# Shared rows of the deformable layers: an identity product on TensorE in place of additions on VectorE

## The edit

The two shared rows are no longer added by VectorE. Ahead of the last tap of a pair's contraction (k = 8, pairs 1 to 7), TensorE multiplies the two rows that YA holds by a 128x128 identity and accumulates the product into the pair's sums in PSUM: four products a pair (two parts, of 44 and 20 columns, for each of two banks). They wait until the pair before has been copied. ScalarE then copies all ten rows of the pair, not eight. The waits for VectorE's additions are gone, and the statistics of the last chunks move accordingly.

```diff
--- before.py
+++ after.py
@@ -293,7 +293,7 @@
         s_ar = [sem(f"offsets_arranged_{i}_of_four") for i in range(4)]
         s_u, s_nd, s_g = sem("offset_distances_ready"), sem("y_terms_ready"), sem("tent_products_ready")
         s_un, s_se = sem("samples_ready"), sem("samples_copied")
-        s_ct, s_yc, s_yd = sem("rows_contracted"), sem("rows_copied"), sem("shared_rows_added")
+        s_ct, s_yc = sem("rows_contracted"), sem("rows_copied")
         s_am, s_fd, s_fb = sem("reach_ready"), sem("reach_stored"), sem("reach_loaded")
         s_red = sem("chunk_reach_ready")
         s_rw, s_ro, s_rs, s_rp = (sem("far_weights_ready"), sem("far_offsets_spread"), sem("far_samples_ready"),
@@ -832,14 +832,6 @@
                         ins = spread_part(v, c, a, b, i)
                 ins.then_inc(s_zv, 1)
 
-            def add_shared_rows(L, j):
-
-                dve.wait_ge(s_yc, NM * L + j + 1)
-                for s in range(2):
-                    for own, new in row_parts(4 + 2 * (j % 2) + s, s, 0, GR * j - 1, 2):
-                        ins = v.tensor_tensor(own, own, new, ALU.add)
-                ins.then_inc(s_yd, 1)
-
             def far_link(ins, last=False):
 
 
@@ -1001,18 +993,12 @@
                     if n == 0:
                         bound_offsets(L, 3)
                         reach(L, 3)
-                    j = n // 2 - 2
-                    if n % 2 == 0 and j >= 1:
-                        add_shared_rows(L, j)
                 many = far_taps(L)
-                dve.wait_ge(s_yd, (NM - 1) * L + NM - 3)
-                for ch in range(NM - 3):
+                dve.wait_ge(s_yc, NM * L + NM - 1)
+                for ch in range(NM - 2):
                     chunk_stats(YA, ch)
-                for j in (NM - 2, NM - 1):
-                    add_shared_rows(L, j)
-                    dve.wait_ge(s_yd, (NM - 1) * L + j)
-                    chunk_stats(YA, j - 1)
                 dve.wait_ge(s_yc, NM * (L + 1))
+                chunk_stats(YA, NM - 2)
                 link(chunk_stats(YA, NM - 1))
                 far_samples(L, many)
                 channel_stats(vec(f"db{L}"))
@@ -1248,7 +1234,7 @@
 
             def copy_rows(L, j):
 
-                rho = 1 if j == 0 else 2
+                rho = 1 if j == 0 else 0
                 y = GR * j - 1 + rho
                 act.wait_ge(s_ct, NM * L + j + 1)
                 for s in range(2):
@@ -1537,9 +1523,12 @@
                         pe.wait_ge(s_se, UNITS * L + 2 * NU * (j + 1))
                         if j >= 2:
                             pe.wait_ge(s_yc, NM * L + j - 1)
-                        if j >= 3:
-                            pe.wait_ge(s_yd, (NM - 1) * L + j - 2)
                     for k in range(first, end):
+                        if k == K - 1 and j >= 1:
+                            pe.wait_ge(s_yc, NM * L + j)
+                            for s in range(2):
+                                for old, new in row_parts(4 + 2 * (j % 2) + s, s, 0, GR * j - 1, 2):
+                                    t_.matmul(new, con("ident"), old, start=False, stop=False, skip_group_check=True)
                         for r in range(2):
                             for s in range(2):
                                 bank = 4 + 2 * (j % 2) + s
```

## The program it belongs to

```python
def deform_conv(x, w, b, ow, ob):                 # x: 8 images, 16 channels, 64 x 64
    off = conv2d(x, ow, ob).reshape(Bn, K, 2, Hh, Ww)          # K = 9 taps
    cy = iy + dy + off[:, :, 0];  cx = ix + dx + off[:, :, 1]
    samp = four bilinear neighbours of (cy, cx), weighted      # (B, C, K, H, W)
    return jnp.einsum('bckhw,ock->bohw', samp, w.reshape(O, C, K)) + b[None, :, None, None]

h = relu(group_norm1(deform_conv(x, w1, ...), g1, be1)) + x
h = relu(group_norm1(deform_conv(h, w2, ...), g2, be2)) + h
```

## Where the time went without the edit

| what | value |
|---|---|
| median of 3 runs | 721.15 us (720.96 to 722.04) |
| the profiled execution's own time | 719.2 us |
| its span in the trace | 717.1 us |
| VectorE busy | 600.1 us (84%), 853 instructions |
| TensorE busy (matmul) | 568.6 us (79%), 13258 instructions |
| ScalarE busy | 452.2 us (63%), 803 instructions |
| a 64x64 fp32 weight load of the sampling, mean | 136 ns |

### One profiled run, no edit

One profiled execution on the slowest core, in us unless ns is written; L12 is line 12 of the kernel. 1 busy time (PEld: TensorE's weight loads), 2 busy tenths in 40 slices (PEclk: granted clock), 3 DMA queues, 4 the chain that ended last, 5 costly groups with the idle time before them and its releaser, 6 DMA issues.

```text
span 717.1 us, 29386 instructions
## 1 busy us (share of the span) xinstructions
PE 568.6 (79%) x13258; PEld 406.4 (57%) x13258; DVE 600.1 (84%) x853; ACT 452.2 (63%) x803; POOL 217.7 (30%) x386
## 2 busy tenths in 40 slices
PE   2709999999987798888886698769888888659491
PEld 1305887765653576666665465347666666537380
DVE  6998999953439999999998443999999999885866
ACT  2776775233226799999993322669999999251614
POOL 1005000010265475666500027346566550000000
PEclk9959999999999799999999798989999999969796
DMA  5004000000579898888730066979888972000003
GB/s 218 0 1 119 4 4 21 4 4 20 129 227 400 261 309 297 291 280 271 258 132 2 3 172 223 390 238 304 295 287 274 275 259 102 3 1 5 2 5 117
DMA packets 40441, 111.20 MB, mean 155 GB/s; under 512 B 17285, under 2 KB 22085, under 8 KB 32121
## 3 DMA queue, kind: packets, MB, share of 16 engines
q0 software_dynamic: 25152, 87.87, 36.1%
q1 hardware_dynamic: 15160, 21.42, 9.8%
HBM read 92.25 MB, written 19.65 MB: 156 GB/s over the span
## 4 chain that ended last, share of the span: by engine, by line
DVE 51%; PE 40%; issue 4%; ACT 3%; DMA 1%; SPq 0%; DVEq 0%; ACTq 0%
PE psum L1435 12%; DVE arena L820 12%; DVE arena L823 10%; DVE arena L822 10%; PE psum L1489 9%; PE psum L1644 6%; DVE arena L812 5%; PE psum L1523 3%; PE psum L1501 2%; PE psum L1453 2%; PE psum L1654 2%; PE psum L1393 1%; DVE arena L678 1%; PE psum L1547 1%; PE psum L1377 1%
## 5 line engine op out<-in xcount | busy, mean ns | idle before, releaser
L1523 PE MATMUL psum<-arena 64*64 64x297 f32 (+4 forms) x4512 | 219.7, 339 | 46.5 <-DVE arena L823 43.8
L1523 PEld LDWEIGHTS psum<-arena 64*64 64x64 f32 x4512 | 166.4, 136 | 107.0 <-DVE arena L823 53.4
L1740 POOL DMA_DIRECT2D arena<-offsets_by_batch x256 | 150.2, 617 | 127.2 <-DVE arena L823 74.3
L1241 ACT ACTIVATE arena<-psum 128x396 f32<-128x396 f32 (+1 forms) x192 | 86.4, 513 | 36.3 <-PE psum L1523 24.0
L1489 PE MATMUL psum<-arena 32*32 32x512 f32 x2304 | 86.6, 640 | 21.3 <-issue 15.4
L820 DVE SCALAR_TENSOR_TENSOR arena<-arena 128x396 f32<-128x396 f32 (+1 forms) x192 | 98.2, 553 | 1.4 <-ACT arena L1228 0.3
L1435 PE MATMUL psum<-arena 32*32 32x512 f32 x2592 | 93.7, 597 | 0.0
L822 DVE SCALAR_TENSOR_TENSOR arena<-arena 128x792 f32<-128x792 f32 (+3 forms) x96 | 92.2, 961 | 0.0
L823 DVE SCALAR_TENSOR_TENSOR arena<-arena 128x792 f32<-128x792 f32 (+3 forms) x96 | 92.2, 960 | 0.0
L1228 ACT ACTIVATE arena<-arena 128x792 f32<-128x792 f32 (+1 forms) x96 | 82.4, 863 | 1.8 <-DMA arena<-offsets_by_batch 1.8
L1489 PEld LDWEIGHTS psum<-arena 32*32 32x32 f32 x2304 | 49.0, 106 | 56.5 <-issue 42.5
(11 more groups left out here) (169 smaller groups left out, 641.1 us busy)
## 6 DMA issues: line engine op xcount, KB each, us to landing
arena<-offsets_by_batch POOLq DMA_DIRECT2D x224, 288.0 KB, 5.3
arena<-offsets_by_batch POOLq DMA_DIRECT2D x32, 312.0 KB, 6.0
offsets<-arena SPq DMA_DIRECT2D x32, 256.0 KB, 8.0
offsets_by_batch<-offsets SPq DMA_DIRECT2D x184, 24.0 KB
arena<-columns POOLq DMA_DIRECT2D x24, 160.0 KB, 6.4
columns<-arena POOLq DMA_DIRECT2D x8, 320.0 KB, 6.7
arena<-in_x SPq DMA_DIRECT2D x4, 512.0 KB, 5.5
out<-arena SPq DMA_DIRECT2D x8, 256.0 KB, 2.2
```

The lines of the kernel that those rows point to most:

```text
L1241: ins = a.activation(ap(to + half * 2 * K * SX, [[SR, 2], [SX, 2 * K], [1, w]]), ap_ps(bank, [[CH, 2], [w, 2 * K], [1, w]], half * 2 * K * ...
L1523: ins = t_.matmul(ps_t(s, bank + r, first * K * w, many * K * w), window, ap(g_at(unit, d0) + first * TW + s * w, [[GS + TW, many], [SLOTS ...
L1740: g.dma_start(cols(in_at(n, axis), in_rows(n) * W, 64 * r + 32 * half, 32), bass.AP(batch_d.tensor, 2 * (4 * r * NB + n) * INS + axis * in ...
```

## Measured

Run time went up by 1.0%.

The changed kernel takes 727.83 us (median of 6 runs, 726.58 to 729.48) against 721.4 us for the kernel before (717.92 to 722.63, 6 runs). The ratio is 1.0101, with a 95% interval from 1.0078 to 1.0124: it is slower, where the forecast was 718.4 us.

A forecast was written before the change was run, and what follows sets the result against it. The prediction took VectorE to bound the stage: 721.15 us, less 3.1 for the additions leaving it, plus 0.4 for the layers' ends, gave 718.4 us. It gave 8 chances in 10 to 716.9 to 720.7 us.

The forecast's parts named there:

- VectorE bounds the stage, and 0.39 us a pair leave it: Stage of the change, both layers: VectorE is the bound; ten groups of additions between batches leave it, 3.9 us gained.
- ScalarE's wider copies cost 0.17 us a pair and fit: ScalarE's copies of each pair: 128 more columns cost about 0.17 us, fitting closely within its idle time.
- The fifth of the gain taken off: Allowance on the 3.9 us gain for moments when ScalarE ends last, leaving 3.1 us.
- The products take up to 1.1 us a pair: TensorE's four fp32 products a pair: eight instructions at a 136 ns weight load each, nothing overlapped, 1.1 us.
- Inside the layer they are hidden, because TensorE idles 2.2 us a pair: Products in the contraction's single-tap piece inside a layer: covered by TensorE's idle time of about 2.2 us a pair.
- ScalarE has 0.8 us of slack a pair: ScalarE inside a layer: idle some 0.8 us of a pair's 18.6 us, by its busy share.
- The ends of the layers cost 0.2 us each: Last contraction and copy of each layer grow, last additions go, statistics hide part: net 0.2 us lost, 0.4 in all.
- The rival: Full-array products cost 2 us a pair, delaying samples, ScalarE and VectorE; layer ends lose 2 us: about 723 us; slower 0.09.

## Afterwards

### Why the prediction was wrong

**The main cause.** The change is slower because the new products sit directly in front of the sampling of each pair's last unit (two batches of three units are a pair), on a circle through TensorE, ScalarE and VectorE that had only about 0.47 us to spare in 19.23 us a pair, and 0.08 us once the 0.39 us of additions had left VectorE (an estimate: one turn takes 19.87 us now, less 1.00 for the products and 0.11 for the wider copies, is 18.76). They take 1.07 us there; ScalarE's work, and then VectorE, comes late by 1.03 us in every pair from the middle of a layer on, where 0.39 us was saved. By the traces the batches of the two layers take 5.96 us more. With the products left out and all else kept the kernel took 717.81 us, 0.9962 of the kernel before, and the wait was gone. With the same products, and the tap behind them, one unit later, behind that sampling, the kernel took 717.24 us, 0.9959 of the kernel before, and the chain of waits had VectorE alone in it. The change as made had a ratio of 1.0101.

**VectorE bounds the stage, and 0.39 us a pair leave it.** Right. With the products left out, or moved, the batches are 9.42 us where they were 9.42 and 9.81 in turn. The saving is real; it only appears where nothing else ends last.

**ScalarE's wider copies cost 0.17 us a pair and fit.** They fit, and cost less: a pair's four copies take 0.87 us instead of 0.76, and with the products left out and the wide copies kept VectorE did not wait (717.81 us). The fifth of the gain taken off for moments when ScalarE ends last came from no row; in its place stood a wait of 1.03 us in each pair.

**The products take up to 1.1 us a pair.** The number is right, 1.07 us for eight instructions, and the way to it was luck: it took eight 64x64 loads of 136 ns with nothing overlapped. The loads here are 128x128, take 192 ns each and do overlap, one instruction in about 134 ns. The sampling's 48 matmuls on 64x64 tiles take 2.3 us, 48 ns each. The Trainium skill, page "TensorEngine Tiling (Array Packing)", section "Key Properties", says that different tiles load weights and multiply in parallel and that a change of tiling mode drains the engine. The trace agrees with the first: 48 loads of 136 ns fit in those 2.3 us. Of the second there is a bound: with every product made twice, the second eight, which come without a change of form, took 0.89 us, so at most about 0.2 of the 1.07 us goes to the change in front of them (an estimate); what the change back costs no run here separates.

**Inside the layer they are hidden, because TensorE idles 2.2 us a pair.** This is the step that failed. The share was about right (a pair takes 19.23 us, not 18.6, which came from no row; 6.06 of 50 us idle are 2.3 us of it), but the idle share of a window says how much room there is, not where. TensorE's idle stretch of 1.78 us lay behind the sampling of the pair's last unit, where it waits for VectorE; the products were put in front of it, and ScalarE, which waited 0.62 us for this sampling before, waited 1.55 us. The prediction's reason, that the piece of the contraction there has a single tap, holds for the number of instructions and says nothing on who waits behind them. With every product made twice the longer batch of a pair grew by another 0.90 us, the 0.89 us of the second set: no slack was left at that place.

**ScalarE has 0.8 us of slack a pair.** The same error once more. Its idle time was the wait for that very sampling (0.62 us) and for the one at the same place in the batch behind it (0.43 us). Once the sampling came, ScalarE ran eight microseconds without a gap up to the term that VectorE takes next; a delay at the start of such a run comes out whole at its end.

**The ends of the layers cost 0.2 us each.** Too small: the first layer's end took 13.10 us against 11.25, 1.85 more. The prediction counted one set of products and let the statistics hide part. There are two sets on this path, that of pair 6 ahead of the last sampling and that of pair 7 in the last contraction, about 1.1 us each, and the dropped addition gives back 0.46; with the products left out this end took 10.75 us, 2.35 less. In the second layer the end took 4.47 us more than before, about 2.5 of it the idle stretch spoken of below. In the whole time the ends are the lesser part: with products for the last two pairs alone the kernel took 721.47 us, 1.0012 of the kernel before, an interval from 0.9989 to 1.0036.

**The rival named the path.** Late samples making ScalarE and VectorE wait was written down as the way to 723 us, but tied to products of 2 us and to more than TensorE's summed slack. The wait came at 1.07 us; it was 0.64 us a pair beyond what was saved, near the 0.5 us named there, and the first layer's end lost 1.85 of the 2 us named. All slower outcomes together had a chance of 0.09, too low for a step whose place in the order had not been looked at.

**What stays open.** The profiled runs differ by several microseconds outside the changed stage. Between the aggregation of the first layer and the second batch of the next one there are 78.1 us before, 74.7 after, and 74.7 to 78.5 in the four trials; in it TensorE has idle stretches up to 3.94 us (before) with no releaser. An idle stretch of about 2.9 to 3.1 us ahead of the second layer's aggregation is there in the changed kernel and in three of the trials, not in the kernel before nor in the one that kept the additions for pairs 1 to 5. The traces hold one hint. In the four kernels with the 3 us stretch one packet of an instruction queue is recorded inside it (in the changed kernel at 633.1 us of a stretch from 632.1 to 635.2), and VectorE goes on 1.8 to 2.1 us later. In the two kernels without the stretch there is none at that place. TensorE's 3.94 us (from 429.15 to 433.09 us) has one at 430.7 as well. That points to the loading of instructions; no run tested it. In the changed kernel and in the one with the products one unit later alike, the stretch between the layers is 3.4 us shorter than before, which flatters both totals. By the traces these stretches make the total uncertain by up to about 3 us, an estimate; the batch times above do not depend on them.

### What to carry to other kernels

Moving work off the bound engine moves it into someone's queue: look up the instruction behind which it lands, who waits for that one, and whether the target's idle time comes before or after it. An idle share summed over a window is a budget only for work placed in the gap itself. Where engines feed each other in a circle, add up one turn of the circle and compare it with the bound engine's own work; here the difference was 0.47 us, less than half of the 1.11 us put in, and shifting the same work by one unit turned a loss of 1.0% into a gain of 0.4%. Count the room left after the change: taking 0.39 us off VectorE also took it off the slack of the circle, since the circle was then to be compared with 18.84 us and no longer with 19.23.

### What the runs showed of the hardware

- Eight full-array fp32 instructions (four products of 44 and 20 columns against a 128x128 identity) take 1.07 us; their weight loads, 192 ns each and overlapping, fill 0.97 us of it. Sixteen with the same identity take 1.96 us, with sixteen weight loads: the weights are loaded anew each time, and the second eight take 0.89 us.
- TensorE at 76.16 us busy of 80 did not slow VectorE at all, and at 72.27 of 80 VectorE waited 1.03 us a pair, both at a granted clock of 1.00. The busy share ranks these two kernels the wrong way round.
- In four of the six kernels VectorE stood still for 2.9 to 3.1 us ahead of the same instruction, where the profile names no releaser, each time with one packet of an instruction queue recorded 1.8 to 2.1 us before it went on; in the two others no such packet is recorded there and the stretch was 0.6 us. These kernels differ by a few lines, and the difference of about 2.5 us is close to the 2.7 us that the change was forecast to gain.
